# Pre-norm attention and MLP on eight cores: the first stage's normalisation split between two engines, and its key and query evictions moved to another

**Trace summary.** One profiled execution on the slowest core, in us unless ns is written; L12 is line 12 of the kernel. 1 busy time (PEld: TensorE's weight loads), 2 busy tenths in 40 slices (PEclk: granted clock), 3 DMA queues, 4 the chain that ended last, 5 costly groups with the idle time before them and its releaser, 6 DMA issues.

```text
span 1621.3 us, 46503 instructions; the slowest of 8 cores (1613.9 to 1621.3 us)
## 1 busy us (share of the span) xinstructions
PE 1562.4 (96%) x18031; PEld 610.9 (38%) x18031; DVE 856.8 (53%) x1472; ACT 1422.7 (88%) x1466; POOL 201.6 (12%) x280
## 2 busy tenths in 40 slices
PE   3979999999999999999999999989999999999999
PEld 2642343233234324323432432222224445445444
DVE  5854645653664566366466455553537653453353
ACT  5969999999999999999999999999996775675670
POOL 0240000000000000000010000004400222013200
PEclk9999999999999999999999999999999999999999
DMA  9834323322333332233243243367312787239913
GB/s 262 253 68 77 78 60 80 93 64 64 86 84 61 73 88 62 57 81 88 45 103 75 51 93 84 71 179 256 135 63 92 135 179 140 68 90 202 224 57 156
DMA packets 79317, 173.40 MB, mean 107 GB/s; under 512 B 9984, under 2 KB 33920, under 8 KB 78080
## 3 DMA queue, kind: packets, MB, share of 16 engines
q1 hardware_dynamic: 48960, 113.53, 22.1%
q0 software_dynamic: 30144, 56.90, 21.4%
HBM read 146.54 MB, written 33.03 MB: 111 GB/s over the span
## 4 chain that ended last, share of the span: by engine, by line
PE 87%; ACT 2%; DMA 1%; issue 1%; DVE 1%; SPq 0%; DVEq 0%; ACTq 0%
PE ps_m L1164 19%; PE ps_m L1147 19%; PE ps_x L319 18%; PE ps_m L969 10%; PE ps_m L999 10%; PE ps_m L1175 6%; ACT pp L1326 2%; PE ps_m L1015 1%; PE ps_x L859 1%; PE ps_x L314 1%; DMA swb<-raw 1%; DMA prep<-sT_in 0%; SPq L369 0%; PE ps_x L403 0%; PE ps_m L1150 0%
## 5 line engine op out<-in xcount | busy, mean ns | idle before, releaser
L1326 ACT ACTIVATE pp<-ps_m,biasM 128x1024 bf16<-128x1024 f32 x1024 | 1089.7, 1117 | 12.1 <-PE ps_m L1150 9.5
L1147 PE MATMUL ps_m<-qb,kb 64*128 64x512 bf16 x1024 | 395.8, 387 | 11.4 <-ACT pp L1326 7.3
L1164 PE MATMUL ps_m<-pp,vb 128*32 128x512 bf16 x4096 | 398.5, 390 | 0.0
L1150 PE MATMUL ps_m<-qb,kb 64*128 64x512 bf16 x1024 | 397.1, 388 | 0.0
L1147 PEld LDWEIGHTS ps_m<-qb,kb 64*128 64x128 bf16 x1024 | 94.5, 92 | 385.7 <-issue 385.5
L319 PE MATMUL ps_x<-XT,wqk 128*32 128x512 bf16 x2688 | 219.3, 382 | 1.8 <-DVE raw L354 1.8
L1175 PE MATMUL ps_m<-pp,mats 128*32 128x512 bf16 x2048 | 199.9, 380 | 0.0
L1164 PEld LDWEIGHTS ps_m<-pp,vb 128*32 128x32 bf16 x4096 | 99.9, 93 | 218.0 <-issue 217.9
L969 PE MATMUL ps_m<-prep,vb 128*128 128x512 bf16 x768 | 171.0, 379 | 0.0
L354 DVE TENSOR_SCALAR raw<-ps_x,cols 128x512 bf16<-128x512 f32 x89 | 66.8, 750 | 183.5 <-PE ps_x L319 181.7
L1689 POOL DMA_DIRECT2D prep<-qwT_in x96 | 50.8, 530 | 811.3 <-DVE prep L1439 794.6
(11 more groups left out here) (153 smaller groups left out, 1680.5 us busy)
## 6 DMA issues: line engine op xcount, KB each, us to landing
prep<-sT_in SPq DMA_DIRECT2D x96, 256.0 KB
XT<-rows_in POOLq DMA_DIRECT2D x48, 512.0 KB, 8.7
xt<-x_in SPq DMA_DIRECT2D x32, 512.0 KB, 7.3
prep<-qwT_in POOLq DMA_DIRECT2D x96, 128.0 KB, 4.5
w_bf<-wout SPq DMA_DIRECT2D x48, 256.0 KB, 4.8
swb<-raw SPq DMA_DIRECT2D x168, 64.0 KB, 2.0
XT<-x_in SPq DMA_DIRECT2D x16, 512.0 KB, 6.5
x2scr<-XT SPq DMA_DIRECT2D x16, 512.0 KB, 2.9
```

Of the source, the lines that this page charges most:

```text
L1147: t.matmul(ps_s[:, o0:o0 + 512], kb[0:64, k0:k0 + 128], qb_[0:64, q0:q0 + 512], start=True, stop=True, tile_position=(0, 0))
L1150: t.matmul(ps_s[:, o0 + 512:o0 + 1024], kb[64:128, k0:k0 + 128], qb_[64:128, q0:q0 + 512], start=True, stop=True, tile_position=(64, 0)).t ...
L1164: t.matmul(ps_o[32 * i:32 * i + 32, :], vb[:, v0 + 32 * i:v0 + 32 * i + 32], pp[:, h0:h0 + 512], start=(kt == 0), stop=(kt == 31), tile_po ...
L1326: s.activation(pp[:, (j % NPB) * 1024:(j % NPB) * 1024 + 1024], ps_s[:, (j % 2) * 1024:(j % 2) * 1024 + 1024], AF.Exp, bias=biasM[:, p % 2 ...
```

**Old kernel.**

| | us |
|---|---|
| time, median of 3 runs (1624.79 to 1822.1) | 1656.59 |
| the profiled execution's own time | 1622.87 |
| its span, slowest of 8 cores (1613.9 to 1621.3) | 1621.3 |
| busy in the span: TensorE / ScalarE / VectorE / GpSimd | 1562.4 / 1422.7 / 856.8 / 201.6 |
| busy from 0 to 120 us: TensorE / ScalarE / VectorE / GpSimd | 78.3 / 87.6 / 77.7 / 28.8 |
| last normalisation of the first stage ends | 97.7 |
| the second stage's first matmul | 114.7 |

**Task.**

```python
x = x + attn(layernorm(x))        # x: 4 x 4096 x 1024, f32; 16 heads of 64
x = x + ffn(layernorm(x))         # three blocks of two 4-bit LoRA linears

def attn(x):
    q, k, v = x @ Wq.T + bq, x @ Wk.T + bk, x @ Wv.T + bv
    q, k = rope(q), rope(k)       # a rotation of neighbouring elements by the position
    p = softmax(q @ k.T / 8)      # per head, over all 4096 positions
    return (p @ v) @ Wo.T + bo
```

**Modification.** In the first stage the tiles 3, 7, 11, ..., 31 are normalised by GpSimd instead of ScalarE, with a semaphore of their own (x_nrg), and the keys and queries of the first pair are taken out of PSUM by ScalarE instead of VectorE, two steps after their projection instead of three. ScalarE now waits before the first half of a group for the square (sqg_done) and for the rotation (rope_done) that read the buffer of raw last.

```diff
@@ -129,7 +129,7 @@
     return NUSE + [r for r, item in enumerate(REST) if item == ("O", i)][0]
 NFIRST = sum(len(f) for f in FIRST) + 8
 
-NV1 = 16
+NV1 = 28
 
 
 def last_v_use(g):
@@ -196,6 +196,7 @@
         x_rs = sem("x_rs")
         x_nb = sem("x_nb")
         x_nrm = sem("x_nrm")
+        x_nrg = sem("x_nrg")
         x_tp = sem("x_tp")
         x_t = sem("x_t")
 
@@ -488,6 +489,13 @@
 
                 NR = {0: (0, 0), 1: (0, 2), 2: (64, 0), 3: (64, 2), 4: (0, 1), 5: (64, 1)}
 
+                def wait_norm(e, g):
+
+                    if g % 4 == 3:
+                        e.wait_ge(x_nrg, (g + 1) // 4)
+                    else:
+                        e.wait_ge(x_nrm, g + 1 - (g + 1) // 4)
+
                 def p1_sy(sy):
                     for g in range(32):
                         if g == 2:
@@ -499,7 +507,7 @@
                             sy.dma_start(ropC, ropeC).then_inc(c_rope, 16)
                             sy.dma_start(ropS, ropeS).then_inc(c_rope, 16)
                         if g >= NX:
-                            sy.wait_ge(x_nrm, g - NX + 1)
+                            wait_norm(sy, g - NX)
                         sy.dma_start(xt[:, (g % NX) * 1024:(g % NX) * 1024 + 1024],
                                      x_in[g * 128:(g + 1) * 128, :]).then_inc(x_ld[g % NX], 16)
                     sy.wait_ge(c_rope, 32)
@@ -510,8 +518,19 @@
                     g_.dma_start(wqk[:, 0:2048], wqk_in[0]).then_inc(wqk_ld[0], 16)
                     g_.wait_ge(x_ld[4], 16)
                     g_.dma_start(wvb[:, 0:2048], wv_in[0]).then_inc(wv_ld[0], 16)
+                    def norm(g):
+                        g_.wait_ge(x_nb, g // 2 + 1)
+                        if g >= 4:
+                            g_.wait_ge(x_tp, g - 3)
+                        g_.tensor_scalar(out=xn[:, (g % 4) * 1024:(g % 4) * 1024 + 1024],
+                                         in0=xt[:, (g % NX) * 1024:(g % NX) * 1024 + 1024],
+                                         scalar1=rs[:, g:g + 1], scalar2=nb[:, g:g + 1],
+                                         op0=ALU.mult, op1=ALU.add).then_inc(x_nrg, 1)
+
+                    TILES = {0: (3, 7, 11, 15), 2: (19, 23), 4: (27, 31)}
                     for r in range(6):
-
+                        for g in TILES.get(r, ()):
+                            norm(g)
                         swap_dma(g_, r)
                         if r == 5:
                             continue
@@ -556,7 +575,7 @@
 
                 def freed(u):
 
-                    n = sum(kind == "V" for (k, kind, arg) in order[:u + 1])
+                    n = sum(kind != "N" for (k, kind, arg) in order[:u + 1])
                     return n, u + 1 - n
 
 
@@ -566,7 +585,7 @@
                     for k in range(18):
                         if k < 16:
                             for g in (2 * k, 2 * k + 1):
-                                t.wait_ge(x_nrm, g + 1)
+                                wait_norm(t, g)
                                 if g >= 4:
                                     t.wait_ge(x_t, g - 3)
                                 for c in range(NCH):
@@ -587,7 +606,7 @@
                             if u == 3:
                                 t.wait_ge(b1_mm, 3)
                             if u >= 4:
-                                if order[u - 4][1] == "V":
+                                if order[u - 4][1] != "N":
                                     t.wait_ge(v1_free, freed(u - 4)[0])
                                 else:
                                     t.wait_ge(aux_free, freed(u - 4)[1])
@@ -621,6 +640,19 @@
                     s.activation(vb[:, arg * 512:arg * 512 + 512], ybank(u), AF.Identity
                                  ).then_inc(v1_free, 1)
 
+                def evict_qk(s, kind, arg, u):
+                    r = RG[(kind, arg // 2)]
+                    if arg % 2 == 0 and r >= 2:
+                        s.wait_ge(sqg_done, r - 1)
+                        s.wait_ge(rope_done, r - 1)
+                    s.wait_ge(aux_full, u + 1)
+                    c0 = (r % 2) * 1024 + (arg % 2) * 512
+                    s.activation(raw[:, c0:c0 + 512], ybank(u), AF.Identity,
+                                 bias=(col_bq(0) if kind == "Q" else col_bk(0))
+                                 ).then_inc(v1_free, 1)
+                    if arg % 2 == 1:
+                        s.drain().then_inc(raw_done, 1)
+
                 def p1_act(s):
                     s.wait_ge(c_cols, 16)
                     for k in range(18):
@@ -634,6 +666,8 @@
                         if 1 <= k < 17:
                             s.wait_ge(x_nb, k)
                             for g in (2 * k - 2, 2 * k - 1):
+                                if g % 4 == 3:
+                                    continue
                                 if g >= 4:
                                     s.wait_ge(x_tp, g - 3)
                                 s.activation(xn[:, (g % 4) * 1024:(g % 4) * 1024 + 1024],
@@ -649,9 +683,13 @@
                         for u, (ko, kind, arg) in enumerate(order):
                             if kind == "V" and ko + 2 == k:
                                 evict_v(s, arg, u)
+                            elif kind != "N" and ko + 2 == k:
+                                evict_qk(s, kind, arg, u)
                     for u, (ko, kind, arg) in enumerate(order):
                         if kind == "V" and ko + 2 >= 18:
                             evict_v(s, arg, u)
+                        elif kind != "N" and ko + 2 >= 18:
+                            evict_qk(s, kind, arg, u)
                     bound_bias(s, 0)
 
                 def p1_dve(v):
@@ -686,15 +724,8 @@
                             v.drain().then_inc(nm_done, 1)
 
                     def evict(kind, arg, u):
-                        if kind == "V":
-                            return
                         if kind == "N":
                             norm1_max(arg, u)
-                        else:
-                            r = RG[(kind, arg // 2)]
-                            if arg % 2 == 0 and r >= 2:
-                                v.wait_ge(sqg_done, r - 1)
-                            evict_raw(v, 0, kind, arg, u, r, ybank(u))
 
                     def rope(kind, g, r):
                         rope_a(v, 0, kind, g, r)
@@ -735,6 +766,7 @@
                             if kind == "V" and arg == 13:
                                 rope("K", 2, 4)
                             if kind == "K" and arg == 7:
+                                v.wait_ge(raw_done, 6)
                                 v.tensor_tensor(sqb[:, 1024:2048], raw[:, 1024:2048],
                                                 raw[:, 1024:2048], ALU.mult
                                                 ).then_inc(sqq_done, 1)
```

**Estimate beforehand.** ScalarE was taken to set the first stage's pace; 2.2 us less work and 2 us less idle, against 1 us of new waiting, gave 3 us less: from 1624.8 to 1622 us, range 1614 to 1660.

**After the run.** About level: a run takes 0.21% more time than it did.

| | before | changed |
|---|---|---|
| time, median of 20 runs each, us | 1624.86 | 1628.07 |
| ratio | | 1.0021, 95% interval 1.0014 to 1.0027 |
| profiled execution: slowest span, us | 1621.3 | 1624.1 |
| profiled execution: mean span of the eight cores, us | 1617.7 | 1620.3 |
| first matmul of the second stage, mean of the cores, us | 114.4 | 116.8 |

The kernel is 0.2% slower. The ratio, and the medians of the cores' mean span given further down, leave out runs in which a die ran slowed; the medians of the time are of all runs, and the 1656.59 us given at first was the median of only three. The last two rows, read from the timelines of the eight cores, put the loss into the first stage: it ends 2.4 us later and the rest takes as long as before.

What follows compares the result with a forecast made beforehand.

Steps and rivals of the forecast that it cites:

- ScalarE loses 2.2 us net: First stage, ScalarE: eight normalisations leave (9.9 us), twelve key and query evictions (7.1 us) and six 0.1 us drains come.
- 2 us of ScalarE's idle time come back: First stage: VectorE loses twelve evictions, 9.0 us, so its statistics come earlier and ScalarE idles 2 us less.
- 1 us of waiting for the rope: ScalarE's queue, first stage: waiting for GpSimd's square and the rope before overwriting raw costs an estimated 1 us.
- Sum: Whole kernel: 3 us less, all from the first stage; nothing in the 1500 us of attention and MLP changes.
- GpSimd takes 2.5 us for a tile: First stage, GpSimd's normalisation: about 2.5 us for a tile of 1024, from 1.274 us for 512 f32 elements.
- The transposes start no later by it: First stage: GpSimd starts together with ScalarE on the pair's other tile; both tiles took ScalarE 2.5 us in sequence.
- The tail behind the last tile does not change: End of the first stage: the tail is TensorE's projections and does not change.
- The 1500 us behind it: Attention and MLP after the first stage: nothing changes there.

**Why the prediction was wrong.**

It forecast 3 us less and the kernel takes 3.2 us more (1628.07 against 1624.86 us). **The main cause of the loss is a wait that was named and put at 1 us: ScalarE, which now writes the keys and queries into a double buffer, waits in its queue for VectorE's rope, the rotation that frees the buffer, 3.1 us in all on seven cores and 4.9 on the slowest, because GpSimd's square and the new normalisation behind it hold one rope instruction for 3.85 us instead of 0.69.** It is shown by the changed kernel with two more buffers, so that the wait is gone and all work is left: the mean span of its eight cores, as the median over the runs, was 1616.69 us (10 runs, 1615.7 to 1617.3), that of the changed kernel beside it 1619.29 (11 runs, 1619.0 to 1620.0), that of the kernel before 1616.66. In the profiles a stretch of the first stage was compared, from ScalarE's instruction for the eighth of the 16 pairs of tiles to the first matmul of the second stage (mean of the eight cores): 66.2 and 66.3 us without the wait, 69.0 and 69.2 with it, 67.4 before.

Two steps of the prediction failed. The first is the length of this wait: 1 us was an estimate without a working, and it was 2.8 to 2.9. The kernel before already had the sign, VectorE's 128x2 instruction of 1.39 us beside GpSimd's square, where it takes 0.14 alone; the prediction read only GpSimd's duration, not what it does to its neighbour. The second is the saving itself, and in the sum it is the larger miss: ScalarE was to have 2.2 us less to do and has 0.7 more in that stretch. Even without the wait the kernel takes as long as before, not 3 us less.

The Trainium skill has the hold in "SBUF — State Buffer", section "SBUF: two separate sides": a VectorE instruction with two SBUF inputs and a GpSimd one that reads SBUF exclude each other, and the one that starts later waits for the other to end. The trace agrees that it is a stop and not a sharing: 3.85 us is close to the sum 0.69 + 1.91 + 1.19 = 3.79. It differs on whom it strikes: by its record the rope's add started 0.23 us before the square, and still ended after both of GpSimd's instructions.

The single steps, for that stretch (eight steps of ScalarE, 5.07 us each before where it did not wait, and the tail behind them):

- **ScalarE loses 2.2 us net: wrong.** A pair of normalisations takes 2.37 us and one alone 1.24, so 1.13 go with a tile, not 1.23. An eviction adds 0.59 us from start to start. That the forecast had 0.594 is luck: it was the duration of ScalarE's eviction of the values, which adds only 0.48 from start to start; that of keys and queries lasts 0.69 and overlaps the next instruction by 0.1. The drain behind the second of a group costs 0.28 us, not 0.1: a gap of 0.17 and the lost overlap of 0.11. Over all that is 9.0 - 7.1 - 1.7 = 0.2 us saved. But three of the eight tiles lie in the stretch where loads set the pace, and one in the tail, where TensorE does, and save nothing. In the eight steps four normalisations leave (4.5 us), seven evictions (4.1) and four drains (1.1) come: 0.7 us **more**.
- **2 us of ScalarE's idle time come back: right in size.** Before, two of the steps took 6.5 and 6.1 us; what exceeds 5.07 is 2.4 us of waiting for VectorE. With the wait for the rope removed, 0.6 was left, 1.8 less.
- **1 us of waiting for the rope: 2.8 to 2.9 us**, by the two comparisons of the changed kernel without and with two more buffers.
- **Sum:** +0.7 - 1.8 + 2.9 = +1.8 us; the stretch grew by 1.6 and 1.8.
- **GpSimd takes 2.5 us for a tile: wrong, 1.2 us**, which kept the hold on the rope shorter than it would else have been. **The transposes start no later by it: right**; none of TensorE's waits for a normalised tile was ended by GpSimd (on core 1 ScalarE ended all 15).
- **The tail behind the last tile does not change: right.** From the last statistics to the bias of the softmax it was 23.7 us before and 23.8 after. The 1500 us behind it did not change either (1503.3 and 1503.5).

What is not accounted for: the mean spans differ by 2.6 us and the times by 3.2, of which this stretch explains about 1.7. With two more buffers the stretch is 1.2 us shorter than before, and the mean span is the same. So about 1 us goes lost outside of it in both kernels; the wait is not the reason, and where it goes was not found. The start of the eighth pair, which lies before the stretch, differs by up to 1.4 us between executions of these kernels, and was 0.8 later in the changed kernel's first profile but 0.3 earlier in its second. The time is that of the slowest core, and in both profiles of the changed kernel this was the one core where the instruction held at the first place came earlier in the rope and the wait was 4.9 or 5.5 us instead of 3.1. That this makes the rest is likely, but was not isolated. TensorE's granted clock fell for some microseconds after these waits, but ScalarE's steps took no longer by it, and in the tail it cost 0.3 us on the slowest core of the first profile and nothing on the others of that profile.

Each half of the change alone does not pay either. With the normalisation alone moved the stretch took 68.0 us, since VectorE's steps with a rope (6.5 to 7.0 us) then set the pace; with the evictions alone 72.2. The halves need each other, but even together and without the wait the 1.2 us won in the stretch do not show in the whole time (mean span 1616.69 us against 1616.66 before).

**What to carry to other kernels.**

Before work is given to GpSimd, look in the trace at what VectorE does at that moment. Here VectorE's instructions with two inputs in SBUF stood until GpSimd was through (0.69 us became 3.85), so GpSimd's duration was a cost of VectorE's, and of whoever waited for VectorE. An eviction that moves to another engine takes its waits along into that engine's queue, where everything behind it waits too; the buffers have to be deep enough for the new distance. And count savings only in the stretch where the relieved engine sets the pace, from start to start and with the drains.

**What the runs showed of the hardware.**

- One VectorE instruction was held across two GpSimd instructions in a row: 0.69 us became 3.85 (square 1.91 and normalisation 1.19), 2.68 and 2.81 with the square alone, and 1.45 with the normalisation alone, which itself then took 2.04 us instead of 1.19.
- VectorE's statistics, which read one operand from SBUF, were not held. On core 0 of the changed kernel (timeline):

```profile
...
31.13 1.20 POOL L525 TENSOR_SCALAR xn<-xt,rs,nb 128x1024 bf16<-128x1024 f32 x1 [12.52 <-DVE nb L710]
...
31.45 0.68 DVE L702 BATCH_NORM_STATS2 st<-xt 128x6 f32<-128x512 f32 x1
...
```

GpSimd's normalisation and VectorE's statistic run side by side at their usual 1.20 and 0.68 us.
- GpSimd normalised 128x1024 f32 into bf16 in 1.19 us (one tensor in), while a product of two bf16 tensors of that size took it 1.91 us. The Trainium skill, "GPSIMD Engine Reference", section "Elementwise — side-by-side cycle accounting", also has two inputs as the dearer case; its best case is 1.8 cycles an element at 1.2 GHz, from which an estimate for 1024 elements is 1.5 us, and the trace shows less with one input.
